# A three-layer feature-crossing network on one core: the first chunk is done in two halves

## The edit

Chunk 0 alone is done in two halves of 256 columns. Columns are renumbered (the order of `ids`) so that the first eight gathers bring the first half. Each half has its own store, `xi` load, five half items (one tile, then four times four tiles of 256 columns), accumulator (`acc0`, `g_ps`) and split. The second half's items (5 to 9) are used after units 3, 7, 11, 15 and 19 of chunk 0, and its split comes after the sixth batch of four units. The items of chunk 1 come after units 28 to 51 of chunk 0; VectorE makes all nine there, where three were made ahead before. The first 16 units of chunk 0 wait for the parts of `w1h` and `w1l` that they use instead of for all of them, VectorE makes the last four parts of `w1l` between half items, and its addition for W0 waits for the first eight gathers.

```diff
+FIRST_HALF_AFTER = {3: 5, 7: 6, 11: 7, 15: 8, 19: 9}
+FIRST_ITEM_AFTER = {28: 0, 31: 1, 34: 2, 37: 3, 40: 4, 42: 5, 45: 6, 48: 7, 51: 8}
+FIRST_MAKE_HALF_AFTER = {0: 8, 1: 9}
+FIRST_MAKE_ITEM_AFTER = {3: 0, 4: 1, 5: 2, 6: 3, 7: 4, 8: 5, 9: 6, 10: 7, 11: 8, 12: 9, 13: 10, 14: 11}
+HALF_X1_AFTER = 5
+def half_tiles(k):
+    r = k % HALF_ITEMS
+    return [T0 - 1] if r == 0 else list(range(2 * QT * (r - 1), 2 * QT * r))
...
@@ SyncE
+            def load_half(m):
+                cols = slice(m * HALF, (m + 1) * HALF)
+                for s2 in range(2):
+                    sp.dma_start(xi[s2 * FIELDS:(s2 + 1) * FIELDS, 0, cols], x0_dram[0, 0:FIELDS, cols])\
+                        .then_inc(xi_loaded[0] if m else xi_first_loaded, 16)
+                for k in range(m * HALF_ITEMS, (m + 1) * HALF_ITEMS):
+                    tiles = half_tiles(k)
+                    if k >= ZRING:
+                        sp.wait_ge(z_ready, k - ZRING + 1)
+                    for s2 in range(1 if len(tiles) == 1 else 2):
...
-            store_x0(1, 0)
-            load_chunk(0, 0, range(ITEMS), True)
+            sp.wait_ge(gathered_first, 16 * HALF_GATHERS)
+            store_half(0, 0)
+            sp.wait_ge(x0_stored[0], 32)
+            load_half(0)
+            sp.wait_ge(gathered[0], slot_gathers(0, 1))
+            store_half(0, 1)
+            sp.wait_ge(x0_stored[0], 64)
+            load_half(1)
             store_x0(1, 1)
             load_chunk(0, 1, range(ZRING))
...
@@ VectorE
             dve.wait_ge(w0b_loaded, 16)
+            dve.wait_ge(gathered_first, 16 * HALF_GATHERS)
             nc.vector.tensor_tensor(w0_sb[FIELDS:P, 0, :], w0_sb[FIELDS:P, 0, :], w0b_sb[FIELDS:P, 0, :], ALU.add)
...
-            for r in range(ITEMS):
-                make_item(0, -1, r, True)
-            split_x1(0, -1)
-            for r in range(ZRING):
-                make_item(0, 0, r, False)
+            for p in range(W1P // 2):
+                make_w1l(p)
+            for k in range(HALF_ITEMS):
+                make_half_item(k)
+            make_w1l(W1P // 2)
+            split_half_x1(0, x1_first_ready, x1_first_split, x1_first_summed)
+            for p in range(W1P // 2 + 1, W1P):
+                make_half_item(HALF_ITEMS + p - W1P // 2 - 1)
+                make_w1l(p)
...
@@ TensorE
-            transpose_x0(0, 1)
-            for r in range(ITEMS):
-                use_item(0, -1, r)
-            pe.wait_ge(w1l_ready, W1P)
-            pe.wait_ge(w1h_ready, W1P)
+            pe.wait_ge(gathered_first, 16 * HALF_GATHERS)
+            nc.tensor.transpose(x0t_ps[:, 0:P], xg[:, 0, 0:P], ident).then_inc(x0t_first_done, 1)
+            for k in range(HALF_ITEMS):
+                use_half_item(k)
+            pe.wait_ge(gathered[0], slot_gathers(0, 1))
+            pe.wait_ge(x0t_first_ready, 1)
+            nc.tensor.transpose(x0t_ps[:, P:2 * P], xg[:, 0, P:2 * P], ident).then_inc(x0t_done, 1)
...
                 for u in range(UNITS):
+                    if k == 0 and u < 4 * PERQ and u % 2 == 0:
+                        pe.wait_ge(w1h_ready, u // 2 + 1)
+                        pe.wait_ge(w1l_ready, u // 2 + 1)
+                    if k == 0 and u == UNITS // 2:
+                        pe.wait_ge(x1_split, 1)
...
+                    if k == 0 and u in FIRST_HALF_AFTER:
+                        use_half_item(FIRST_HALF_AFTER[u])
...
@@ order of the columns
-    ids = _np.asarray(inputs["ids"]).reshape(NCHUNK, 2, GATHERS, FIELDS)
+    ids = _np.asarray(inputs["ids"]).reshape(NCHUNK, 2, 2, HALF_GATHERS, FIELDS)
...
-        "ids": ids.transpose(1, 3, 0, 2).reshape(P, NCHUNK * GATHERS),
+        "ids": ids.transpose(2, 4, 0, 1, 3).reshape(P, NCHUNK * GATHERS),
```

More of the change, by code:

```diff
@@ L84 @@
 X3_AFTER = 15
+HALF = NC // 2
+HALF_GATHERS = GATHERS // 2
+HALF_ITEMS = 5
+EXTRA = 2 * HALF_ITEMS - ITEMS
+HALF_RING = [(k + 2) % ZRING for k in range(2 * HALF_ITEMS)]
+FIRST_HALF_AFTER = {3: 5, 7: 6, 11: 7, 15: 8, 19: 9}
[6 more added lines that the diff above has]
+    return [T0 - 1] if r == 0 else list(range(2 * QT * (r - 1), 2 * QT * r))
 def item_tiles(r):
@@ L198, in cin_tower @@
         gathered = [sem(f"gathered_{i}") for i in range(GC)]
+        gathered_first = sem("gathered_first")
         x0_stored = [sem(f"x0_stored_{i}") for i in range(GC)]
+        xi_first_loaded = sem("xi_first_loaded")
+        x1_first_ready = sem("x1_first_ready")
+        x1_first_split = sem("x1_first_split")
+        x1_first_summed = sem("x1_first_summed")
+        x0t_first_done = sem("x0t_first_done")
+        x0t_first_ready = sem("x0t_first_ready")
         w0_loaded = sem("w0_loaded")
@@ L245, in scale_of, with slot_gathers @@
         def scale_of(par, q, f):
-            col = (q // 2) * FIELDS + f
-            return x0t_sb[:, par, q % 2, col:col + 1]
+            col = (q % 2) * FIELDS + f
+            return x0t_sb[:, par, q // 2, col:col + 1]
+        half_ps = [acc0[:, 0:HALF], g_ps[:, 0:HALF]]
+        xs_half = xs[:].rearrange("p a b n -> p a (b n)").rearrange("p a (t n) -> p a t n", n=HALF)
+        z_half = z[:].rearrange("p a b n -> p a (b n)").rearrange("p a (t n) -> p a t n", n=HALF)
+        def slot_gathers(s, uses):
+            return 16 * GATHERS * uses - (16 * HALF_GATHERS if s == 0 else 0)
         @block.sync
@@ L261, in store_x0, with store_half @@
             def store_x0(uses, s):
-                sp.wait_ge(gathered[s], 16 * GATHERS * uses)
+                sp.wait_ge(gathered[s], slot_gathers(s, uses))
+                for m in range(2):
+                    store_half(s, m)
+            def store_half(s, m):
                 for b2 in range(2):
-                    cols = slice(b2 * NC // 2, (b2 + 1) * NC // 2)
-                    src = xg[b2 * FIELDS:(b2 + 1) * FIELDS, s, :].unsqueeze(1).to_broadcast([FIELDS, 2, NC // 2])
+                    cols = slice((2 * m + b2) * P, (2 * m + b2 + 1) * P)
+                    src = xg[b2 * FIELDS:(b2 + 1) * FIELDS, s, m * P:(m + 1) * P]\
+                        .unsqueeze(1).to_broadcast([FIELDS, 2, P])
                     sp.dma_start(x0_dram[s, :, cols].rearrange("(copy f) n -> f copy n", f=FIELDS), src)\
@@ L282, in load_xs, with load_chunk @@
                         .then_inc(xs_loaded[r % ZRING], 16 if r else 32)
-            def load_chunk(g, c, items, first=False):
+            def load_chunk(g, c, items):
                 s = c % GC
                 if items[0] == 0:
-                    sp.wait_ge(x0_stored[s], 32 * g + 32 * (c // GC + 1))
+                    sp.wait_ge(x0_stored[s], 64 * g + 64 * (c // GC + 1))
                     load_xi(s, c % 2)
                 for r in items:
-                    if not (first and r < ZRING):
-                        sp.wait_ge(z_ready, at(g, c, ITEMS, r - ZRING + 1))
+                    sp.wait_ge(z_ready, at(g, c, ITEMS, r - ZRING + 1 + EXTRA))
                     load_xs(s, r)
-            store_x0(1, 0)
-            load_chunk(0, 0, range(ITEMS), True)
+            def load_half(m):
[8 more added lines that the diff above has]
+                    for s2 in range(1 if len(tiles) == 1 else 2):
+                        first = s2 + 2 * tiles[0]
+                        src = x0_dram[0, first:first + FIELDS, cols]
+                        src = bass.AP(src.tensor, src.offset, [[NC, FIELDS], [2 * NC, len(tiles)], [1, HALF]])
+                        sp.dma_start(xs_half[s2 * FIELDS:(s2 + 1) * FIELDS, HALF_RING[k], 0:len(tiles), :], src)\
+                            .then_inc(xs_loaded[HALF_RING[k]], 32 if len(tiles) == 1 else 16)
+            sp.wait_ge(gathered_first, 16 * HALF_GATHERS)
[6 more added lines that the diff above has]
+            load_half(1)
             store_x0(1, 1)
@@ L307, in _ @@
             run_chunks(sp, chunk)
-            sp.wait_ge(z_ready, ITEMS * NCHUNK)
+            sp.wait_ge(z_ready, ITEMS * NCHUNK + EXTRA)
             sp.dma_start(wt1_sb, wt1[0:3 * H, :].rearrange("(k p) m -> p k m", p=H)).then_inc(top_loaded, 16)
@@ L321, in _, with gather @@
             pool.wait_ge(rows_ready, 1)
-            def gather(chunk, copies, s):
+            def gather(chunk, copies, s, first=False):
                 nc.gpsimd.tensor_copy(rows_chunk[:, s, :], rows_sb[:, bass.ds(GATHERS * chunk, GATHERS)])\
@@ L332, in gather @@
                         in_offset=bass.IndirectOffsetOnAxis(ap=rows_chunk[:, s, j:j + 1], axis=0))\
-                        .then_inc(gathered[s], 16)
+                        .then_inc(gathered_first if first and j < HALF_GATHERS else gathered[s], 16)
             for c in range(GC):
-                gather(c, c + 1, c)
+                gather(c, c + 1, c, c == 0)
             with pool.Fori(0, NG - 1) as g:
@@ L342, in _ @@
                     pool.wait_ge(x0t_done, GC * g + c + 1)
-                    pool.wait_ge(x0_stored[c], 32 * g + 32)
+                    pool.wait_ge(x0_stored[c], 64 * g + 64)
                     gather(GC * g + c + GC, GC * g + c + GC + 1, c)
```

(114 more changed lines are left out.)

## What the kernel has to compute

```python
e = stack([tbl_f[ids[:, f]] for f in range(64)], axis=1)     # (512, 64, 16)
x_vec = e
for W, b in params:                                          # three layers, 128 outputs each
    z = einsum('bhd,bfd->bhfd', x_vec, e).reshape(B, h * f, d)
    x_vec = einsum('oc,bcd->bod', W, z) + b[None, :, None]
    outs.append(x_vec.sum(axis=2))
h = concatenate([concatenate(outs, axis=1), dense_ctx], axis=1)
h = maximum(h @ W_top1 + b_top1, 0.0)
h = maximum(h @ W_top2 + b_top2, 0.0)
y = h @ W_top3
```

## The kernel as it stood

| what | value |
|---|---|
| time, median of 3 (lowest to highest) | 1171.91 us (1170.0 to 1177.85) |
| span of the profiled execution (its own time) | 1173.6 us |
| TensorE (PE) busy | 1120.8 us, 96% |
| VectorE (DVE) busy | 1016.6 us, 87% |
| ScalarE (ACT) busy | 907.7 us, 77% |
| GpSimd (POOL) busy | 359.5 us, 31% |
| TensorE busy in the first 30 us | 0.38 us |
| TensorE busy from 120 to 180 us | 59.91 us, VectorE 58.63 us |

### One profiled run, no edit

How to read it: one execution, slowest core, us unless ns; L and a number is a source line. 1 busy time by engine, 2 the same in 40 slices (tenths; PEclk the granted TensorE clock), 3 DMA queues, 4 the chain that set the end, 5 groups by cost and what they waited for, 6 DMA issues and landing times.

```text
span 1173.6 us, 17780 instructions
## 1 busy us (share of the span) xinstructions
PE 1120.8 (96%) x4468; PEld 783.3 (67%) x4468; DVE 1016.6 (87%) x1596; ACT 907.7 (77%) x3205; POOL 359.5 (31%) x292
## 2 busy tenths in 40 slices
PE   0689999999999999999999999999999999999999
PEld 0257666766767767676767767666766876666656
DVE  4369999999997699999998679999999789999970
ACT  3068888888886689798887568888888678889961
POOL 7888888332406024060715106052000000000000
PEclk9999999999999999999999999999999999999999
DMA  6864333323435233232344513333333523312020
GB/s 230 179 145 99 76 82 77 79 75 88 91 101 130 80 92 80 77 77 71 83 109 108 138 53 82 73 80 74 77 108 95 150 67 77 72 37 84 1 108 1
DMA packets 63677, 105.75 MB, mean 90 GB/s; under 512 B 10673, under 2 KB 19761, under 8 KB 62674
## 3 DMA queue, kind: packets, MB, share of 16 engines
q1 hardware_dynamic: 47170, 85.55, 28.5%
q10 hardware_dynamic: 8208, 16.86, 4.9%
q0 software_dynamic: 8192, 2.11, 1.8%
HBM read 100.28 MB, written 4.20 MB: 89 GB/s over the span
## 4 chain that ended last, share of the span: by engine, by line
PE 80%; ACT 7%; issue 5%; DVE 4%; POOL 3%; DMA 1%; DVEq 0%; SPq 0%; ACTq 0%
PE acc L603 18%; PE y_act_ps L670 13%; PE y_act_ps L674 12%; PE y_act_ps L672 12%; ACT batch_sb L411 6%; PE small_ps L651 5%; PE g_ps L636 4%; PE y_dve_ps L674 4%; PE y_dve_ps L670 4%; PE y_dve_ps L672 4%; POOL xg L330 3%; DVE batch_sb L550 2%; DVE part L520 1%; PE small_ps L630 1%; PE y_act_ps L692 1%
## 5 line engine op out<-in xcount | busy, mean ns | idle before, releaser
L411 ACT ACTIVATE batch_sb<-y_act_ps,x0t_sb 128x128 f32<-128x128 f32 x3072 | 823.2, 438 | 168.6 <-PE y_act_ps L674 164.6
L330 POOL DMA_INDIRECT xg<-in_table,rows_chunk x256 | 339.4, 1326 | 75.8 <-issue 73.6
L670 PE MATMUL y_act_ps<-w1h,x1h 128*128 128x512 f32 x768 | 354.2, 461 | 8.4 <-issue 5.2
L550 DVE SCALAR_TENSOR_TENSOR batch_sb<-y_dve_ps,x0t_sb,batch_sb 128x128 f32<-128x128 f32 x1024 | 286.6, 341 | 68.4 <-PE y_dve_ps L674 68.2
L674 PE MATMUL y_act_ps<-w1h,x1l 128*128 128x512 f32 x768 | 303.1, 395 | 0.0
L672 PE MATMUL y_act_ps<-w1l,x1h 128*128 128x512 f32 x768 | 302.1, 393 | 0.0
L603 PE MATMUL acc<-z,w_sb 128*128 128x512 f32 (+1 forms) x544 | 262.2, 603 | 11.5 <-DVE z L488 11.5
L570 DVE TENSOR_TENSOR acc<-acc,batch_sb 128x1536 f32<-128x1536 f32 x128 | 224.5, 1754 | 9.3 <-DVE batch_sb L550 2.0
L670 PEld LDWEIGHTS y_act_ps<-w1h,x1h 128*128 128x128 f32 x768 | 145.4, 189 | 88.9 <-issue 41.8
L488 DVE TENSOR_TENSOR z<-xi,xs 128x1024 f32<-128x1024 f32 (+1 forms) x144 | 166.3, 1155 | 26.7 <-DMA xs<-x_scratch 24.7
L520 DVE TENSOR_REDUCE part<-acc 128x128 f32<-128x1536 f32 x64 | 183.2, 2862 | 0.0
(11 more groups left out here) (54 smaller groups left out, 475.4 us busy)
## 6 DMA issues: line engine op xcount, KB each, us to landing
xs<-x_scratch SPq DMA_DIRECT2D x256, 256.0 KB, 4.0
w_sb<-in_w ACTq DMA_DIRECT2D x52, 256.0 KB, 3.4
g_sb<-in_w SPq DMA_DIRECT2D x2, 2048.0 KB, 15.0
xg<-in_table,rows_chunk POOLq DMA_INDIRECT x256
x_scratch<-xg SPq DMA_DIRECT2D x32, 128.0 KB, 3.3
xi<-x_scratch SPq DMA_DIRECT2D x32, 128.0 KB, 2.8
batch_sb<-in_w ACTq DMA_DIRECT2D x3, 1024.0 KB, 7.0
xs<-x_scratch SPq DMA_DIRECT2D x16, 128.0 KB
```

What stands on the lines that cost most here:

```text
L330: nc.gpsimd.indirect_dma_start(out=xg[:, s, j * DIM:(j + 1) * DIM], out_offset=None, in_=table, in_offset=bass.IndirectOffsetOnAxis(ap=row ...
L411: last = nc.scalar.activation(batch_sb[:, b, i, n * H:(n + 1) * H], y_act_ps[i][:, n * H:(n + 1) * H], ACT.Copy, scale=scale_of(par, q, f))
L550: last = nc.vector.scalar_tensor_tensor(out=slot, in0=y_dve_ps[j % 2][:, n * H:(n + 1) * H], scalar=scale_of(par, q, f), in1=slot, op0=ALU ...
L670: nc.tensor.matmul(y_ps[:], x1h[:, par, cols], w1h[:, fs, :].rearrange("h f o -> h (f o)"), start=True, stop=False)
```

## Expected

TensorE was taken as the limit once layer 1 runs, waiting for data before that. Chunk 0 would end near 41.3 + 63.1 - 1.65 + 8.4 = 111.2 us instead of 123.9, 12.7 us sooner: 1159 us, range 1153 to 1167.

## Timing with the edit

The kernel now needs 0.53% less time.

The median of 20 runs fell from 1172.08 us (kernel before) to 1165.88 us (1161.31 to 1176.27): a ratio of 0.9947, with a 95% interval of 0.9925 to 0.997. That is 6.2 us faster, clear of the scatter by that interval, and half of the 12.7 us that the sum gave. Single executions of the changed kernel lie up to 15 us apart. The profiled executions show the same step: spans of 1173.6 and 1166.7 us.

A forecast was written before the change was run, and what follows sets the result against it.

The forecast's parts named there:

- the 12.7 us that the sum gave: End of TensorE's chunk 0: predicted at 111.2 us instead of 123.9, so 12.7 us sooner.
- The start of layer 1: Chunk 0: layer 1 would start near 60.8 - 9.5 - 10 = 41.3 us.
- its first step: Chunk 0's store: eight gathers landed by about 16 us, queue busy with W1 until 20.1, store about 9.5 us earlier.
- The work moved into chunk 0: TensorE, chunk 0: the second half's 34 matmuls of 256 columns add 34 x 0.5 / 2 = 8.4 us.
- The step that failed: TensorE's first chunk: the old 63.1 us, less a 1.65 us wait, plus 8.4 us, ending near 111.2 us.
- a wait of 1.65 us: TensorE's first chunk: 1.65 of its 63.1 us waited for chunk 1's first product, now used much later.
- no limit: VectorE, chunk 0: first scaling near 48 us instead of 70.2, some 7 us more work, so it is no limit.
- the shift reaches the end: Later chunks: unchanged, so chunk 0's gain of 12.7 us should reach the end of the kernel.
- The way to the slower side: Chunk 0: late second-half loads, five products each holding up matmuls several us, clock falling; eats 20 us, ends at 1178 us.

## Afterwards

### Why the prediction was wrong by half

**The start of layer 1 was right in its number, and in its first step by luck.** The forecast put it at 41.3 us: eight gathers landed by about 16 us, a store held back until W1 had landed at 20.1 us (9.5 us sooner), and half of the products ahead of layer 1 (10 us less). It came at 42.36. But the chain of waits of the changed kernel shows that the store waited for the gathers:

```profile
13.37 6.52 DMA xg<-in_table,rows_chunk
19.89 0.02 issue
19.90 0.70 SPq L307
```

The eighth gather, issued at 13.37 us, landed only at 19.89, 4 us later than estimated and just when W1's last part came (the first operation that reads it starts at 20.09). So the forecast hit the time of the store through another cause, and no run shows whether W1 would have held it. The store went out 9.6 us sooner than before (19.90 instead of 29.50), and from the store to layer 1 it took 22.5 us instead of 31.3: 8.8 us less, with the first product at 26.9 us and the items behind it every 2.5 us.

**The work moved into chunk 0 was slightly oversized.** The second half's layer-0 matmuls were put at 8.4 us; in the chain of waits they take 0.63 + 4 x 1.73 = 7.6 us.

**The step that failed: TensorE's first chunk was taken as the old one, less a wait of 1.65 us that goes, plus the moved work, with no new wait.** The forecast was 1159 us, 12.7 us faster; the kernel took 1165.88, 6.2 us faster. The sum gave 41.3 + 63.1 - 1.65 + 8.4 = 111.2 us for the end of chunk 0; it came at 117.92. The forecast saw that chunk 1's first item is now used much later, and struck out the wait for its product, but did not look at what else that item waits for. It also waits for the sum of x1, and with halves there are two sums, the later of which VectorE does only behind the sixth batch of four units. TensorE reaches the item at 70.5 us and stands until 75.08: 4.57 us. Its clock falls to 1.2 GHz, and the next stretch takes 6.40 us instead of 3.46: 2.9 us more. These 7.5 us are the main cause of the shortfall. Together with the start that is 1.1 us later, less the moved work that is 0.8 us smaller, they come to 7.8 us, where chunk 0 ended 6.7 us later than forecast (117.92 - 111.2). The 1.1 us in its favour were not isolated. The kernel before ran some of its own first units at the lower clock (granted clock 0.89 in 60 to 75 us), which the forecast kept in its 63.1 us: twelve matmuls from 65.11 to 69.56 us took 4.45 us, about 1.7 us more than at 0.23 us each (an estimate), so some 0.6 us the other way stay open.

That the wait is the cause is shown by two runs. With the wait for the second sum taken away, and nothing else, chunk 1 starts 7.8 us sooner (110.11 us) and the kernel takes 1158.5 us, half a microsecond from the 1159 that was forecast. With the wait kept and the sum done one batch earlier, the wait is 1.14 us and the kernel takes 1160.91 us. What the clock adds is shown by a third, with the wait kept and twenty unused matmuls in the gap: the clock stayed up and the next stretch took 3.46 us. Chunk 1 then started 3.1 us sooner, but the kernel's time, 1170.5 us, did not fall, which stays open.

**VectorE as "no limit" was right of its work and wrong of its order.** It started scaling at 50.8 us (forecast: near 48), and with the wait gone it kept up with TensorE, though without a pause: both were busy for 15.00 us of 75 to 90 us. But an engine that is fast enough on the whole still made TensorE wait, through one short operation (0.41 us) placed late in its stream.

**That the shift reaches the end was right.** 6.0 us at the start of chunk 1 became 6.9 us of span in the profiled executions and 6.2 us of median. The way to the slower side, second-half products that come late and hold up the stream, did not happen: TensorE's timeline has no idle time ahead of any of the second half's five items, the last at 62.19 us.

### What to carry to other kernels

When work is put between instructions of an in-order stream, list every semaphore that the moved instructions wait for, not only the one whose wait you mean to remove, and place each one's producer on its own engine's timeline. When a buffer is split in two, go through the waits that meant "the whole": the consumer that overwrites one bank needs only that bank's reader. And price a gap on TensorE with what follows it: 4.57 us of idle time cost 7.5 us here, 2.9 of them through the lower clock behind it; a gap of 1.14 us at the same place left the clock at 1.00.

### What the runs showed of the hardware

Much of what sets the profiled executions apart behind chunk 1 lies around the two jumps back of TensorE's loop over chunks. From chunk 1 on, the stretch from one chunk's split of x1 to the next agrees between the six profiled kernels within half a microsecond, but for the two stretches with a jump in them, which take 71.8 to 76.8 us. These follow the granted clock (start:end, length, busy us of the engines, clock, DMA share, GB/s; the changed kernel around its first and second jump, the kernel before around its first, the kernel with twenty more matmuls in the gap around its first):

```profile
380.75:452.56 71.81, 70.44 (x289) 50.29 (x288) 62.95 (x100) 58.27 (x209) 19.34 (x18) 1.00 0.33 78
652.98:729.76 76.78, 73.72 (x289) 51.87 (x288) 62.95 (x100) 58.28 (x209) 19.34 (x18) 0.96 0.32 74
386.62:461.14 74.52, 71.78 (x289) 51.18 (x288) 62.94 (x101) 58.25 (x209) 19.34 (x18) 0.98 0.31 75
377.58:452.68 75.10, 72.19 (x289) 51.52 (x288) 62.94 (x101) 58.39 (x209) 21.86 (x18) 0.98 0.31 74
```

In the twelve such stretches of the six kernels the length is 71.8 to 72.6 us at a clock of 1.00, 74.3 to 75.1 at 0.98 and 76.1 to 76.8 at 0.96.

Behind each jump TensorE stands still, 1.3 to 3.3 us in all. With twenty matmuls more ahead of the loop, in the gap or at the very start, it stood twice (0.96 and 1.95 us, or 1.12 and 1.68, at the first jump; 1.58 and 1.74, or 1.21 and 1.44, at the second) where the other four kernels stood once. These two kernels were also 4.6 us slower than the changed one (1170.5 and 1170.45 us against 1165.88). But the second stop is not what sets the length: with one stop of 3.06 us the changed kernel took the longest stretch of all. What the two kernels have in their traces is the lower clock at both jumps, where the changed kernel has it at one; the kernel before, with one stop each time, has it at both too. Whether the longer program brings that about, one trace of each doesn't show. The pages of the Trainium skill have a reason that would fit the stops: "Runtime: NRT & Kernel Launch", Instruction fetch mechanics, says that a taken branch whose target is outside the buffered instructions has to fetch it first. The gaps behind the jump agree with that; no run here shows the fetch itself, nor why the program's length turns one stop into two.
